# Two groups of the first batch stored raw, with the idle row added to them in memory

## What was changed

Groups 1 and 2 of batch 0 (tokens 4 to 11 of each partition) are no longer added to on chip. SyncE stores them as they were loaded, behind the last weight load. GpSimd, when these two stores and the idle row are there, issues two transfers of 1 MB that add the idle row onto them in memory, ahead of its two gathers of w1. GpSimd's own adding goes down from eight tokens to four, all of them ahead of the second gather; VectorE's share of batch 0 goes down from eight tokens to four. All that waited for the four stores of batch 0 waits for two, and for the adding transfers; the stored pieces of batch 1 are as they were.

```diff
+    RAW = (1, 2)
...
-            for b, q in ((0, 0), (0, 2), (0, 3), (0, 1), (1, 0), (1, 1), (1, 2), (1, 3)):
+            sp.wait_ge(w_in[FC - 1], 16)
+            for q in RAW:
+                for h in range(q * TQ // TH, (q + 1) * TQ // TH):
+                    sp.wait_ge(x_in[0][h], 16)
+                sp.dma_start(out_blk[0, :, piece(q), :], x_sb[0][:, piece(q), :]).then_inc(raw_stored, 16)
+            for b, q in ((0, 0), (0, 3), (1, 0), (1, 1), (1, 2), (1, 3)):
                 store_idle(b, q)
...
             get_sixteens(0)
             get_sixteens(1)
+            pool.wait_ge(idle_copied, 1)
+            pool.wait_ge(raw_stored, 16 * len(RAW))
+            for q in RAW:
+                pool.dma_start(out_blk[0, :, piece(q), :], along(idle_row[:, :], TQ), accum_op=ALU.add
+                               ).then_inc(raw_added, 16)
             get_w1(0)
-            pool.wait_ge(idle_copied, 1)
-            add_idle(0, 0, 5)
+            add_idle(0, 0, TQ)
             get_w1(1)
-            add_idle(0, 5, 8)
             pool.wait_ge(singles_listed, 1)
...
-                pool.wait_ge(idle_stored[b], 16 * XQ)
+                pool.wait_ge(idle_stored[b], 16 * (XQ if b else XQ - len(RAW)))
+                pool.wait_ge(raw_added, 16 * len(RAW))
...
-            add_idle(0, 8, 9)
+            add_idle(0, 12, 13)
...
-            add_idle(0, 9, 10)
+            add_idle(0, 13, 14)
...
-            add_idle(0, 10, 12)
-            add_idle(0, 12, 16)
+            add_idle(0, 14, 16)
```

More of the change, by code:

```diff
@@ L252, in spike_ffn @@
         idle_copied = sem("idle_copied")
+        raw_stored = sem("raw_stored")
+        raw_added = sem("raw_added")
         idle_added = [[sem(f"idle_added{b}_{q}") for q in range(XQ)] for b in range(B)]
@@ L326, in store_idle @@
                 sp.dma_start(out_blk[b, :, piece(q), :], x_sb[b][:, piece(q), :]).then_inc(idle_stored[b], 16)
-            for b, q in ((0, 0), (0, 2), (0, 3), (0, 1), (1, 0), (1, 1), (1, 2), (1, 3)):
+            sp.wait_ge(w_in[FC - 1], 16)
[4 more added lines that the diff above has]
+            for b, q in ((0, 0), (0, 3), (1, 0), (1, 1), (1, 2), (1, 3)):
                 store_idle(b, q)
             for b in range(B):
-                sp.wait_ge(idle_stored[b], 16 * XQ)
+                sp.wait_ge(idle_stored[b], 16 * (XQ if b else XQ - len(RAW)))
+            sp.wait_ge(raw_added, 16 * len(RAW))
             sp.wait_ge(singles_scattered, 16 * NE)
@@ L849, in _ @@
             for b in range(B):
-                dve.wait_ge(idle_stored[b], 16 * XQ)
+                dve.wait_ge(idle_stored[b], 16 * (XQ if b else XQ - len(RAW)))
+                dve.wait_ge(raw_added, 16 * len(RAW))
             with dve.If(redo > 1):
```

## The computation

```
x: (2, 2048, 512) f32; cond: (2, 512); w1: (512, 2048); w2: (2048, 512)
rates  = relu(x) * 0.001
c      = cond[:, None, :] + cumsum(rates, axis=1)
fl     = floor(c)
spikes = (fl - prev_fl) / 0.001        # prev_fl: floor of the step before, floor(cond) at first
h      = relu(spikes @ w1 + b1)
out    = x + h @ w2 + b2
```

## The kernel as it stood

| what | value |
|---|---|
| median of 3 runs | 101.7 us (101.28 to 102.36) |
| profiled execution, its own time | 102.48 us |
| its span | 100.7 us |
| TensorE busy | 89.6 us (89%) |
| VectorE busy | 65.8 us (65%) |
| GpSimd busy | 38.7 us (38%) |
| bytes moved by transfers | 29.55 MB, mean 294 GB/s |

### Its profile

One profiled execution on the slowest core, in us unless ns is written; L12 is line 12 of the kernel. 1 busy time (PEld: TensorE's weight loads), 2 busy tenths in 40 slices (PEclk: granted clock), 3 DMA queues, 4 the chain that ended last, 5 costly groups with the idle time before them and its releaser, 6 DMA issues.

```text
span 100.7 us, 1089 instructions
## 1 busy us (share of the span) xinstructions
PE 89.6 (89%) x327; PEld 45.5 (45%) x327; DVE 65.8 (65%) x152; ACT 36.8 (37%) x66; POOL 38.7 (38%) x43
## 2 busy tenths in 40 slices
PE   5999999999999999999978999999899999997000
PEld 5934444444644444453414335443566666662000
DVE  3438899976899997968867787999998000113000
ACT  1886535142375047429459000000754222221000
POOL 6220000000057800005725997970005787188820
PEclk9999999999999999999999999999999999999985
DMA  2999999999999999990000827899999999987850
GB/s 58 298 353 389 422 418 415 410 407 405 414 409 410 384 386 406 405 374 38 7 7 3 300 117 309 218 394 423 423 430 420 427 412 347 210 169 101 102 118 7
DMA packets 8203, 29.55 MB, mean 294 GB/s; under 512 B 1639, under 2 KB 1767, under 8 KB 6914
## 3 DMA queue, kind: packets, MB, share of 16 engines
q1 hardware_dynamic: 6192, 25.43, 63.9%
q0 software_dynamic: 1856, 4.00, 17.7%
q10 hardware_dynamic: 146, 0.01, 0.1%
HBM read 19.48 MB, written 10.75 MB: 300 GB/s over the span
## 4 chain that ended last, share of the span: by engine, by line
PE 51%; POOL 23%; issue 9%; DMA 8%; POOLq 3%; DVE 1%; DVEq 0%
PE ps_table L888 40%; POOL x_sb L386 10%; POOL out L379 10%; DMA out<-x_sb 8%; PE ps_small L1019 4%; POOLq L55 2%; PE ps_idle L904 2%; POOL w_sb L374 2%; PE ps_turn L925 2%; POOL general_x L401 1%; PE ps_idle L914 1%; PE ps_idle L908 1%; PE ps_turn L964 1%; DVE place_hot L693 1%; POOLq L287 1%
## 5 line engine op out<-in xcount | busy, mean ns | idle before, releaser
L888 PE MATMUL ps_table<-w_sb 128*128 128x512 f32 x128 | 58.2, 602 | 0.0
L888 PEld LDWEIGHTS ps_table<-w_sb 128*128 128x128 f32 x128 | 23.5, 192 | 25.8 <-issue 25.3
L368 POOL DMA_INDIRECT rates<-in_x_turned,sixteen_at x8 | 9.3, 1162 | 35.8 <-DVE sixteen_at L615 34.0
L601 DVE SCALAR_TENSOR_TENSOR total_two<-x_sb,total_two 128x1024 f32<-128x1024 f32 x14 | 17.1, 1225 | 2.4 <-DMA x_sb<-in_x 2.0
L454 ACT ACTIVATE w_sb<-w_sb,b_col 128x512 f32<-128x512 f32 (+2 forms) x19 | 12.2, 644 | 17.5 <-DMA w_sb<-in_w_pairs 17.4
L379 POOL DMA_INDIRECT out<-w_sb,to_single x8 | 12.4, 1555 | 13.7 <-DMA out<-x_sb 11.9
L993 PE MATMUL ps_table<-w_sb 128*128 128x512 f32 x32 | 16.4, 598 | 0.1
L748 DVE TENSOR_TENSOR x_sb<-x_sb,ps_idle 128x2048 f32<-128x2048 f32 (+2 forms) x8 | 13.7, 1750 | 0.3
L455 ACT ACTIVATE w_sb<-w_sb,minus_relu_b 128x512 f32<-128x512 f32 (+2 forms) x19 | 12.3, 649 | 0.6
L386 POOL TENSOR_TENSOR x_sb<-x_sb,idle_row 128x512 f32<-128x512 f32 x8 | 10.2, 1274 | 0.6 <-POOL x_sb L386 0.2
L559 DVE SCALAR_TENSOR_TENSOR idle_part<-w_sb,relu_b,idle_part 128x512 f32<-128x512 f32 x8 | 6.0, 750 | 1.8 <-DMA w_sb<-in_w_pairs 1.6
(11 more groups left out here) (152 smaller groups left out, 62.4 us busy)
## 6 DMA issues: line engine op xcount, KB each, us to landing
x_sb<-in_x SPq DMA_DIRECT2D x16, 512.0 KB, 15.1
out<-x_sb SPq DMA_DIRECT2D x8, 1024.0 KB, 8.1
w_sb<-in_w_pairs SPq DMA_DIRECT2D x15, 512.0 KB, 15.9
w_sb<-in_w_pairs SPq DMA_DIRECT2D x2, 256.0 KB, 2.8
b_row<-in_b SPq DMA_DIRECT2D x1, 256.0 KB, 14.7
rates<-in_x_turned,sixteen_at POOLq DMA_INDIRECT x8, 6.4
out<-w_sb,to_single POOLq DMA_INDIRECT x8
w_sb<-in_w,w_at POOLq DMA_INDIRECT x2, 7.1
```

The costliest lines, as they stand in the source:

```text
L368: pool.indirect_dma_start(out=rates[:, col, :], out_offset=None, in_=x_sixteen, in_offset=bass.IndirectOffsetOnAxis(ap=sixteen_at[:, col:c ...
L601: chain(dve.scalar_tensor_tensor(out=total_two[b][:, :, :], in0=tokens, scalar=0.0, in1=total_two[b][:, :, :], op0=ALU.max, op1=ALU.add))
L888: last = pe.matmul(ps_table[c][:, :], table_hidden[:, m, c * P:(c + 1) * P], w2_sb[:, m, :], start=(m == 0), stop=(m == FC - 1))
```

## Measured

Change in run time: +6.6%.

The kernel became slower: 108.44 us (median of 10 runs, 107.7 to 109.73) against 101.98 us of the kernel before beside it. The ratio is 1.0657, with a 95% interval of 1.0601 to 1.0712. The profiled execution took 109.05 us, with a span of 107.2 us.

A forecast was written before the change was run, and what follows sets the result against it. GpSimd's chain, ending 1.8 us after TensorE's, was taken to bound the kernel before, and TensorE's chain after the change. The sum was 101.7 - 1.8 + 1.3 (TensorE's longer wait) = 101.2 us, range 98.8 to 104.6.

The forecast's parts named there:

- the landing of the gathers: GpSimd's queue: both w1 gathers, behind the adding transfers, land near 71 to 73 instead of 70.85; TensorE waits 1.3 us longer.
- what bounds the end, and the gain: Kernel end: GpSimd's chain ends 1.8 us after TensorE's; the change gains at most that, then TensorE's chain bounds.
- the price of adding: Adding transfers on the transfer engines: 11.7 us for 2.1 MB at full share, begun near 53, ended near 65.
- The slower way: Adding holds GpSimd's queue 16 us or issue costs several; second gather 5 us later, 104.9 us; slower by over 1%: 0.33.

## Looking back

### Why the prediction was wrong

The main cause: the two adding transfers hold back the gathers of w1 until the late stores crowd the transfer engines, and TensorE, whose chain had only 1.8 us to spare, starts its general part (the few tokens with more than one spike) at 77.28 instead of 70.85 us. With the adding transfers left out and all else kept, the kernel took 100.5 us, 1.4% faster than before, instead of 108.44 us, 6.6% slower.

- **Wrong: the landing of the gathers.** The failed step is "the two gathers behind them, 1 MB each, would land near 71 to 73 instead of 70.85", from which the prediction took 1.3 us of longer waiting. TensorE's start came 6.4 us later. The 71 to 73 us hold only where the gathers, once the adding is over, have the engines to themselves. But SyncE issues a store at 63.5 and more follow, so from 68 to 78 us gathers and stores share 414 to 451 GB/s. With the stores held until the gathers were in, and the adding unchanged, the general part started at 72.99, inside the forecast 71 to 73; 77.28 - 72.99 = 4.3 us of the delay is this sharing. The Trainium skill, page DMA: Bandwidth & Descriptors, section Issuing engines are not separate DMA queues, says that transfers of all issuing engines run on the same 16 engines and interleave; the trace agrees, by these 4.3 us.
- **Left out: the clock.** After idling from 70.95 to 77.28 TensorE stood at a granted clock of 0.50 (1.2 of 2.4 GHz), and the general part took 24.4 us instead of 21.7. With unused matmuls in the wait the clock stayed at 1.00, the part took 21.7 us and the kernel 107.19 us, a ratio of 1.0518 instead of 1.0657. The Trainium skill, page TensorE: Matmul & The Clock Gate, section What's actually happening, has the array at 1.2 GHz when idle and 2.4 GHz when busy; the trace shows these two levels. The 2.7 us are those of the profiled execution, whose mean clock of 0.937 is at the low end of its executions (0.937 to 0.968); between the medians the filled wait was worth 108.44 - 107.19 = 1.3 us.
- **Right only without the adding: what bounds the end, and the gain.** The prediction read two chains, GpSimd's ending 1.8 us after TensorE's, and allowed the change at most these 1.8 us, because the stores would land several us earlier. Without the adding transfers GpSimd's scatters of batch 1 began at 83.87 instead of 87.70 us, GpSimd waited 3.09 us for VectorE's last row at the end, and the ratio of 0.9857 is about 1.5 us: TensorE's chain was what remained. With the adding transfers this gain did not come. GpSimd's own adding stood behind their issue and the first of SyncE's late stores came at 63.50 instead of 60.36 us; the scatters of batch 1 began at 89.41 us, later than before the change. An estimate from the rows: GpSimd, its last scatter issued at 95.03 + 1.56 us and 0.30 us between issues, would have come to the general rows at 96.89 instead of 95.12 us, 1.8 us late even with TensorE on time.
- **Right, with luck: the price of adding.** The prediction worked out 11.7 us for 2.1 MB at full share, from a stretch (88 to 92 us) with 143 GB/s under the scatters of the kernel before, and an end near 65 us. The adding transfers were issued from 53.90 us, kept the engines full at about 205 GB/s from 58 to 66, and the second landed near 67.5. But the next stretch of the same scatters had 104 GB/s at a share of 0.83, by which the same estimate comes to 2.1 / (104 / 0.83) = 16.8 us:

```profile
92.00:96.00 4.00, 0.53 (x2) 0.00 (x0) 0.69 (x1) 0.00 (x0) 3.39 (x3) 1.00 0.83 104
```

- **The slower way was named, but by other reasons and too small.** The prediction gave 104.9 us for gathers 5 us late, if the adding held the queue for 16 us or its issue cost GpSimd several us, and its range ended at 104.6, below that. The adding was over in about 13.6 us and its issue took 2.79 us; the gathers were late by the stores, and by 6.4 us. The kernel's 108.44 us lie above even 101.7 - 1.8 + 6.4 = 106.3 us, since the clock came on top.

How the loss divides: with plain writes of the same 2 MB in the same place the kernel took 104.21 us, a ratio of 1.0267 (1.0189 to 1.0346). So 1.0267 - 0.9857, some 4 percent, is two more MB ahead of the gathers at the speed of plain writes. The rest up to 1.0657, also some 4 percent, is that adding takes the engines longer than writing: TensorE starts another 2.3 us later (77.28 against 74.97), and its clock falls, which with plain writes stayed at 1.00. GpSimd's issue is the smaller part: the second gather was issued at 64.27 instead of 62.88 with no adding, 1.4 us, and the general part started 5.9 us later (77.28 against 71.38).

Order alone does not mend it. With both gathers issued ahead of the adding transfers the general part started at 72.37 us, but the adding then ran among the stores until about 93 us, GpSimd's scatters waited 27.60 us for it, and the kernel took 116.81 us.

### What to carry to other kernels

An idle stretch of the transfer engines is worth only what can finish in it: here the raw stores fitted, but the adding, which had to wait for them, moved little before 56 us (6 GB/s from 54 to 56) and ended near 67.5, past the first of the late stores at 63.5, and pushed a needed gather into the crowded stretch. Before a transfer is put ahead of others in a queue, find who waits for those others, and price them with the traffic that will be running when their turn comes, not with free engines. And where TensorE has little slack, price a wait that it gains with the slower matmuls that may follow it.

### What the runs showed of the hardware that was not expected

- An adding transfer from SBUF onto HBM moved about 205 GB/s at full share of the engines (58 to 66 us); a plain one of the same shape 358 to 377, and stores with gathers 422.
- Among six stores of 1 MB the same two adding transfers took nearly 30 us from issue to the end (63.55 to about 93), where they had taken about 13.6 us (53.90 to 67.5) with the engines to themselves for most of it.
- GpSimd spent 2.79 us issuing the two adding transfers, and 1.59 us issuing the two plain ones.
- After a wait of 2.36 us before the general part, in the kernel with the stores held, the granted clock stood at 0.50 from 74 to 76 us; after a wait of 3.53 us, with the plain writes, it was 1.00 from 72 to 76 us.
